# Conditioned linear attention: maxima over the partitions taken by TensorE, blank matmuls, and the preamble placed anew

## What was changed

The four `partition_all_reduce` calls of GpSimd go. In place of each, TensorE transposes the column of partial maxima, VectorE takes the maximum of the row and multiplies the identity by it, and TensorE multiplies a matrix of ones by that diagonal, which puts the maximum on every partition. TensorE also gets matmuls of a zero tile whose results nobody reads: 26 at the start, 10 and 5 in the preamble, and 13, 8, 8 and 19 in the last three slots. The steps of the preamble stand in other slots, or elsewhere in a slot, on every engine. In the main loop, SyncE issues the transpose of k ahead of the store and the load of the gate one slot later, and ScalarE makes `yhat` ahead of `k16`.

```diff
@@ tensor engine
             def turn_cond():
+                fill(ps_o, 10)
                 pe.wait_ge(cols_rdy, 2)
...
             def embed(half, dst):
                 pe.wait_ge(in_emb, 16)
+                if half == 0:
+                    pe.wait_ge(wmax_rdy["v"], 1)
+                    fill(ps_v, 5)
                 pe.wait_ge(bias_rdy["vq"[half]], 1)
...
+            def turn_max_weights(key, dst, first, end):
+                for k in key:
+                    pe.wait_ge(wsum_rdy[k], 1)
+                pe.transpose(dst[0:end - first, 0, :], wmax1[:, first:end], ident[:, :]).then_inc(part_ps[key], 1)
+            def turn_max_out():
+                pe.wait_ge(osum_rdy, 1)
+                pe.wait_ge(gam_rdy, 1)
+                pe.transpose(ps_yT[0:1, 0, :], osum[:, :], ident[:, :]).then_inc(part_ps["o"], 1)
+            def turn_max_bounds():
+                pe.wait_ge(bnd1_rdy, 1)
+                pe.transpose(ps_o[:, 0, :], bnd1[:, :], ident[:, :]).then_inc(part_ps["bnd"], 1)
+            def spread_max(key, dst, n):
+                pe.wait_ge(ones_set, 1)
+                pe.wait_ge(diag_rdy[key], 1)
+                pe.matmul(dst[:, 1, 0:n], ones[0:n, :], diag[key][0:n, 0:n], start=True, stop=True).then_inc(max_ps[key], 1)
+            pe.wait_ge(blank_set, 1)
+            for k in range(FILL):          # FILL = 26
+                pe.matmul(ps_v[:, :, :], blank[:, 0:P], blank[:, :], start=True, stop=True)
+            def fill(dst, count):
+                for _ in range(count):
+                    pe.matmul(dst[:, :, :], blank[:, 0:P], blank[:, :], start=True, stop=True)
+            def fill_tail(count):
+                pe.wait_ge(v32_rdy, B)
+                fill(ps_v, count)
...
                 for b in each(n - 2):      # y of sequence b
+                    if b == B - 1:
+                        fill_tail(8)
...
                 for b in each(n - 3):      # output of sequence b
+                    if b == B - 3:
+                        fill_tail(13)
+                    if b == B - 2:
+                        fill_tail(8)
+                    if b == B - 1:
+                        fill_tail(19)
@@ vector engine
+            def peak_row(key, ps, n):
+                dve.wait_ge(part_ps[key], 1)
+                nc.vector.tensor_reduce(peak[key][0:n, :], ps[0:n, 0, :], AX.X, ALU.max).then_inc(peak_rdy[key], 1)
+                dve.wait_ge(peak_rdy[key], 1)
+                ts(diag[key][0:n, 0:n], ident[0:n, 0:n], peak[key][0:n, :], None, ALU.mult).then_inc(diag_rdy[key], 1)
+            def take_max(key, ps, first, end):
+                dve.wait_ge(max_ps[key], 1)
+                nc.vector.tensor_copy(wmax[:, first:end], ps[:, 1, 0:end - first]).then_inc(wmax_rdy[key], 1)
...
             def out_factor():
-                dve.wait_ge(omax_rdy, 1)
-                link(emb_link, ts(omax[:, :], omax[:, :], TINY, None, ALU.max))
+                dve.wait_ge(max_ps["o"], 1)
+                link(emb_link, ts(omax[:, :], ps_yT[:, 1, 0:1], TINY, None, ALU.max))
...
             def tables():
-                dve.wait_ge(bnd_rdy, 1)
-                link(emb_link, ts(bnd[:, :], bnd[:, :], TINY, None, ALU.max))
+                dve.wait_ge(max_ps["bnd"], 1)
+                link(emb_link, ts(bnd[:, :], ps_o[:, 1, :], TINY, None, ALU.max))
@@ gpsimd
-                nc.gpsimd.partition_all_reduce(wmax[:, first:end], wmax1[:, first:end], P, RMAX).then_inc(wmax_rdy[keys], 1)
...
-                nc.gpsimd.partition_all_reduce(omax[:, :], osum[:, :], P, RMAX).then_inc(omax_rdy, 1)
...
-                nc.gpsimd.partition_all_reduce(bnd[:, :], bnd1[:, :], P, RMAX).then_inc(bnd_rdy, 1)
@@ sync engine, one of the moves
-                for b in once(n - 1):
-                    load_w("o", out_W)
...
+                for b in once(n + 1):
+                    load_w("o", out_W)
```

More of the change, by code:

```diff
@@ L29 @@
 AX = mybir.AxisListType
-RMAX = bass.bass_isa.ReduceOp.max
 P = 128
@@ L98, in cond_attention @@
         wmax1 = sb("wmax1", [P, 4])
+        ones = sb("ones", [P, P])
+        blank = sb("blank", [P, D], F16)
+        peak = {k: sb(f"peak_{k}", [P, 1]) for k in ("v", "kq", "o", "bnd")}
+        diag = {k: sb(f"diag_{k}", [P, P]) for k in ("v", "kq", "o", "bnd")}
         wmax = sb("wmax", [P, 4])
@@ L180, in cond_attention @@
         wmax_rdy = {k: sem(f"wmax_rdy_{k}") for k in ("v", "kq")}
+        part_ps, peak_rdy, diag_rdy, max_ps = ({k: sem(f"{name}_{k}") for k in ("v", "kq", "o", "bnd")}
+                                               for name in ("part_ps", "peak_rdy", "diag_rdy", "max_ps"))
+        blank_set, ones_set = (sem(k) for k in ("blank_set", "ones_set"))
         gw_rdy = {k: sem(f"gw_rdy_{k}") for k in "vkq"}
@@ L185, in cond_attention @@
         ct_ps, cu_rdy, ct_rdy, cs_rdy, emb_ps = (sem(k) for k in ("ct_ps", "cu_rdy", "ct_rdy", "cs_rdy", "emb_ps"))
-        emb_link, coef_rdy, gam_rdy, bet_rdy, bnd1_rdy, osum_rdy, omax_rdy, bnd_rdy, rscale_rdy, tabs_rdy = (sem(k) for k in ("emb_link", "coef_rdy", "gam_rdy", "bet_rdy", "bnd1_rdy", "osum_rdy", "omax_rdy", "bnd_rdy", "rscale_rdy", "tabs_rdy"))
+        emb_link, coef_rdy, gam_rdy, bet_rdy, bnd1_rdy, osum_rdy, rscale_rdy, tabs_rdy = (sem(k) for k in ("emb_link", "coef_rdy", "gam_rdy", "bet_rdy", "bnd1_rdy", "osum_rdy", "rscale_rdy", "tabs_rdy"))
         o_fac_rdy, oscale_rdy, ohi_rdy, osplit_rdy = (sem(k) for k in ("o_fac_rdy", "oscale_rdy", "ohi_rdy", "osplit_rdy"))
@@ L228, in cond_attention @@
         KEYS = "vkq"
+        FILL = 26
         @block.sync
@@ L259, in one @@
                     sp.dma_start(xres[:, b % 4, :], x[b]).then_inc(xres_in[b % 4], 16)
+                for b in each(n - 4):
+                    if b >= 4:
+                        sp.wait_ge(o2_rdy, b - 3)
+                    else:
+                        sp.wait_ge(emb_ps, 2)
+                    sp.dma_start(gate[:, b % 4, :], cond[b].partition_broadcast(P)).then_inc(gate_in[b % 4], 16)
                 for b in once(n + 8):
-                    load_cond()
-                for b in once(n - 4):
-                    load_bias("o", out_b)
+                    load_w("v", Wv)
+                for b in once(n + 5):
+                    load_w("q", Wq)
                 for b in each(n):
@@ L270, in one @@
                     sp.dma_start_transpose(xT[:, b % NXT, :, :], x16[:, b % 2, :, :].rearrange("p l d -> p (l d)")).then_inc(xT_in[b % 2], 16)
+                for b in once(n):
+                    load_bias("o", out_b)
+                for b in once(n + 4):
+                    load_cond()
                 for b in each(n - 2):
@@ L279, in one @@
                     sp.dma_start(xin[:, b % 4, :], x[b]).then_inc(x_in[b % 4], 16)
[L280 to L289, removed]
                 for b in once(n + 3):
                     load_emb()
-                for b in each(n - 5):
-                    sp.wait_ge(o3_rdy, b + 1)
-                    sp.dma_start(out[b], ot[:, b % 2, :]).then_inc(out_done[b % 2], 16)
+                for b in once(n + 1):
+                    load_bias("q", bq)
                 for b in each(n - 1):
@@ L299, in one @@
                     sp.dma_start_transpose(kT[:, b % 2, :, :], k16[:, b % 2, :, :].rearrange("p l d -> p (l d)")).then_inc(kT_in[b % 2], 16)
+                for b in once(n + 8):
+                    load_bias("v", bv)
+                for b in each(n - 5):
+                    sp.wait_ge(o3_rdy, b + 1)
+                    sp.dma_start(out[b], ot[:, b % 2, :]).then_inc(out_done[b % 2], 16)
+                for b in once(n + 6):
+                    load_w("k", Wk)
+                for b in once(n + 1):
+                    load_w("o", out_W)
             slots(one)
@@ L377, in one @@
             def one(n):
-                for b in once(n):
+                for b in once(n + 8):
+                    turn_vectors()
+                for b in once(n + 1):
                     token_bias("q", ps_o)
-                for b in once(n):
-                    embed(0, ps_yT)
                 for b in each(n):
@@ L391, in one @@
                     mm.then_inc(y_ps, 1)
+                for b in once(n + 7):
+                    k_bias()
+                for b in once(n + 3):
+                    turn_max_weights("v", ps_v, 2, 4)
+                for b in once(n + 8):
+                    token_bias("v", ps_yT)
+                for b in once(n + 2):
+                    turn_max_weights("kq", ps_k, 0, 2)
+                for b in once(n + 1):
+                    embed(0, ps_yT)
+                for b in once(n - 2):
+                    turn_max_bounds()
                 for b in each(n):
@@ L402, in one @@
                     mm.then_inc(k_ps, 1)
[L403 to L410, removed]
                 for b in once(n - 1):
                     embed(1, ps_o)
-                for b in each(n - 3):
+                for b in once(n + 3):
+                    spread_max("v", ps_v, 2)
+                for b in once(n):
```

(149 more changed lines are left out.)

## The program it belongs to

```python
B, T, D = x.shape                      # 128, 128, 512
xn = layer_norm(x, norm_g, norm_b)
q = softmax((xn @ Wq + bq).reshape(B, T, H, dh), axis=-1)
k = softmax((xn @ Wk + bk).reshape(B, T, H, dh), axis=1)
v = (xn @ Wv + bv).reshape(B, T, H, dh)
ctx = jnp.einsum('bnhd,bnhl->bhdl', k, v)
y = jnp.einsum('bnhd,bhdl->bnhl', q, ctx).reshape(B, T, D)
scale, shift = jnp.split(silu(emb) @ emb_W + emb_b, 2, axis=-1)
h = layer_norm(y, sn_g, sn_b) * (1.0 + scale) + shift
return x + gate_msa * (silu(h) @ out_W + out_b)      # emb and gate_msa are both cond_1024
```

## Where the time went without the edit

| | |
|---|---|
| time, median of 3 runs | 1653.78 us (1653.71 to 1656.22) |
| the profiled execution, own time | 1651.87 us |
| its span in the profile | 1649.7 us |
| TensorE matmul (PE) busy | 1605.6 us, 97% |
| VectorE (DVE) busy | 1309.0 us, 79% |
| ScalarE (ACT) busy | 1202.8 us, 73% |
| GpSimd (POOL) busy | 1166.3 us, 71% |
| chain of waits that ended last | PE 94%, issue 3%, POOL 1%, DVE 1% |

### One profiled run, no edit

How to read it: one execution, slowest core, us unless ns; L and a number is a source line. 1 busy time by engine, 2 the same in 40 slices (tenths; PEclk the granted TensorE clock), 3 DMA queues, 4 the chain that set the end, 5 groups by cost and what they waited for, 6 DMA issues and landing times.

```text
span 1649.7 us, 41987 instructions
## 1 busy us (share of the span) xinstructions
PE 1605.6 (97%) x14453; PEld 1046.3 (63%) x14453; DVE 1309.0 (79%) x3135; ACT 1202.8 (73%) x2853; POOL 1166.3 (71%) x1175
## 2 busy tenths in 40 slices
PE   6799999999999999999999999999999999999995
PEld 4466666666666666666666666666666666666662
DVE  5588888888888888888788888887888888878873
ACT  5477777777777777777777777777777777777763
POOL 1377777777777777777777777777777777777765
PEclk8899999999999999999999999999999999999998
DMA  6367677676677667667677678577678677677653
GB/s 223 71 135 154 142 159 150 150 157 142 159 153 144 162 147 149 162 138 159 156 140 162 148 148 163 139 157 156 140 155 156 145 160 144 155 160 138 150 124 83
DMA packets 482715, 244.99 MB, mean 149 GB/s; under 512 B 413869, under 2 KB 413897, under 8 KB 482505
## 3 DMA queue, kind: packets, MB, share of 16 engines
q1 hardware_dynamic: 482448, 242.30, 68.5%
q10 hardware_dynamic: 56, 0.01, 0.0%
HBM read 108.02 MB, written 33.55 MB: 86 GB/s over the span
## 4 chain that ended last, share of the span: by engine, by line
PE 94%; issue 3%; POOL 1%; DVE 1%; ACT 0%; DMA 0%; ACTq 0%; POOLq 0%; DVEq 0%
PE ps_k L313 20%; PE ps_v L313 20%; PE ps_q L313 20%; PE ps_o L313 20%; PE ps_cy L313 10%; PE ps_yT L442 3%; PE ps_yT L346 0%; DMA rows<-in_L_cond_emb_b_dram 0%; PE ps_cy L337 0%; POOL w_o L932 0%; POOL w_q L942 0%; POOL s_lo L968 0%; DVE w_lo_v L661 0%; POOL qd L965 0%; ACTq L452 0%
## 5 line engine op out<-in xcount | busy, mean ns | idle before, releaser
L313 PE MATMUL ps_k<-xT,w_hi_k 128*128 128x128 f16 x4096 | 356.8, 219 | 0.0
L313 PE MATMUL ps_k<-xT,w_lo_k 128*128 128x128 f16 x2048 | 349.6, 219 | 0.0
L313 PE MATMUL ps_v<-w_hi_v,xT 128*128 128x512 f16 x1024 | 328.2, 382 | 4.0 <-DVE w_lo_v L661 4.0
L313 PE MATMUL ps_q<-w_hi_q,xT 128*128 128x512 f16 x1024 | 328.5, 382 | 3.3 <-DVE q L763 3.3
L569 ACT ACTIVATE ps_yT<-ps_yT,tabs 128x128 f32<-128x128 f32 x512 | 189.0, 429 | 173.6 <-PE ps_yT L442 171.9
L313 PEld LDWEIGHTS ps_k<-xT,w_hi_k 128*128 128x128 f16 x4096 | 314.8, 98 | 0.8 <-issue 0.8
L543 ACT ACTIVATE ps_k<-ps_k,knb,qk_fac 128x128 f32<-128x128 f32 x512 | 218.9, 427 | 115.1 <-DVE knb L755 115.1
L968 POOL TENSOR_TENSOR s_lo<-w_q,s_hi 128x512 f16<-128x512 f32 x128 | 148.5, 1160 | 194.3 <-ACT s_hi L584 194.3
L845 DVE SCALAR_TENSOR_TENSOR w_q<-w_v,ps_yT 128x512 f32<-128x512 f32 x128 | 88.0, 688 | 153.8 <-ACT w_v L578 153.8
L313 PE MATMUL ps_o<-w_hi_o,s_hi 128*128 128x512 f16 x512 | 196.0, 383 | 10.9 <-POOL s_lo L968 10.9
L313 PEld LDWEIGHTS ps_k<-xT,w_lo_k 128*128 128x128 f16 x2048 | 200.4, 98 | 0.0
(11 more groups left out here) (134 smaller groups left out, 3844.4 us busy)
## 6 DMA issues: line engine op xcount, KB each, us to landing
xin<-in_x_dram SPq DMA_DIRECT2D x128, 256.0 KB, 3.0
xres<-in_x_dram SPq DMA_DIRECT2D x128, 256.0 KB, 3.9
embw<-in_cond_dram SPq DMA_DIRECT2D x128, 256.0 KB, 3.7
out_dram<-w_q SPq DMA_DIRECT2D x128, 256.0 KB, 3.6
embw<-in_L_cond_emb_W_dram SPq DMA_DIRECT2D x1, 2048.0 KB, 15.6
xT<-x SPq DMA_TRANSPOSE x128, 4.1
kT<-k SPq DMA_TRANSPOSE x128, 4.3
qT<-q SPq DMA_TRANSPOSE x128, 3.1
```

Of the source, the lines that this page charges most:

```text
L313: mm = pe.matmul(out_ap, lhsT, rhs, start=(at == 0), stop=(at == total - 1))
```

## Measured

Faster: a run takes 1.2% less time than it did.

The changed kernel takes 1635.35 us (1634.40 to 1635.93, four runs) against 1654.18 us (1653.71 to 1656.22): a ratio of 0.9883, 95% interval 0.9866 to 0.9900, or 18.8 us less. It is faster by over 0.2%, by less than the 30 us forecast.

The account below looks back on a forecast made before the run. The prediction took TensorE to bound the main loop (128 slots, about 1564 us), leaving gains only in the some 86 us of head and tail: 15.9 + 6 + 3 + 5, about 30 us, giving 1624 us, range 1611 to 1639 us.

Parts of the forecast that it names:

- The stretches without work on GpSimd: Head, between first value projection and the one at 83.84 us: three idle GpSimd stretches around reductions, 15.9 us, all won back.
- The first projection and the one at 83.84 us at full clock: Head: projections taking 5.18 and 3.90 us, against 2.59 us at full clock, give back about 3 us with TensorE kept busy.
- The first value projection: Head, ahead of the first projection, whose weights wait for two GpSimd reductions: an estimated 6 us more won.
- The tail: Output products run at half clock, 4.45 instead of 2.59 us; an estimated 5 us won if blank matmuls fit the waits.
- The steps that replace a reduction: Cost set against the gains: some 2 us each, partly off the path, left inside the range.
- The rival: Main loop: new order adds a 0.3 us wait to each of 128 slots, 38 us, ending at 1662 us; chance of slower 0.04.

## Review

### Why the kernel became faster, and why the prediction's sum was too high

The main cause of the gain is that GpSimd no longer stands still around its reductions over the partitions, and the two that count are the last, those of the output weight and of the bounds. With all four put back on GpSimd and the rest of the change kept, the kernel took 1659.06 us instead of 1635.35 us, and the stretch from the first value projection (TensorE's first product of the main loop) to that of slot 3 took 53.9 us instead of 33.97 us. GpSimd's rows in that run list each reduction with 0.4 to 0.7 us, but 5.9 to 6.3 us pass unused ahead of the last three and 7.4 to 7.7 us behind them.

What is won is not an earlier maximum but GpSimd's next step. Its rows before the change (in brackets the idle time ahead of a step):

```profile
46.96 0.38 POOL L904 PARTITION_ALL_REDUCE omax<-osum  x1 [6.19 <-issue]
54.77 1.04 POOL L965 TENSOR_TENSOR qd<-q,qmx 128x512 f32<-128x512 f32 x1 [7.44 <-issue]
...
73.61 0.72 POOL L909 PARTITION_ALL_REDUCE bnd<-bnd  x1 [5.92 <-issue]
81.07 0.59 POOL L978 TENSOR_TENSOR yrs<-yve,minus_half 128x1 f32<-128x1 f32 x1 [6.74 <-issue]
```

The same two steps after it:

```profile
50.92 1.05 POOL L1041 TENSOR_TENSOR qd<-q,qmx 128x512 f32<-128x512 f32 x1
...
68.18 0.56 POOL L1052 TENSOR_TENSOR yrs<-yve,minus_half 128x1 f32<-128x1 f32 x1 [1.41 <-DVE yve L822]
```

Both steps lay on the chain that ended last. VectorE had finished `qmx` at 49.31 us and `yve` at 72.41 us, so they ran 5.5 and 8.7 us after their inputs; now they run 0.1 us after them (50.84 and 68.09 us). Together that is 14.1 us, against the 16.2 us by which the stretch shrank. The maximum of the bounds itself comes no sooner: VectorE used it 5.0 us after it had the partial maxima before the change (69.34 to 74.37 us), and 6.8 us after it now (62.49 to 69.30 us).

The Trainium skill (GPSIMD Engine Reference, section "Instruction dispatch") says that the first call to a freshly loaded kernel of GpSimd pays a load of about 6 us that no instruction of a profile shows. The wait ahead of each reduction agrees with that figure, but that it is such a load no row here proves: from 55.3 to 61.0 us, in the silence ahead of one reduction of the run with all four put back, the core's DMA queues list no packet. TensorE's route for these small maxima, from the transpose to the product on all partitions, took 1.6 us for v (18.50 to 20.14) and 2.2 us for k and q (24.45 to 26.68). The Trainium skill (GPSIMD Engine Reference, section "Engine selection") names GpSimd for reductions along the partitions. Here the measurement decides for TensorE.

TensorE's maxima without the new order of the preamble were not tried, so what that order gives or costs by itself stays open.

The forecast added four gains to 29.9 us; the profiled spans differ by 16.4 us. Its terms, one by one:

**The stretches without work on GpSimd, 15.9 us forecast.** Right in the cause, and near in size in part by luck. The forecast took three silent stretches of the chain between the first value projection and the one at 83.84 us and expected all of them back. The chain before the change has four more of over 1 us there, around the same two reductions:

```profile
47.40 2.48 issue
...
67.93 4.53 issue
...
72.48 1.13 issue
...
74.42 1.48 issue
```

All seven make 25.6 us. Without them other work bounds the path: in the changed kernel the chain goes through VectorE's list, the bounds among it, from 57.3 to 71.6 us. The stretch shrank by 16.2 us, and 2.4 us of that is the first projection at a higher clock (5.18 to 2.75 us), which the forecast had in another term; so this term came to 13.8 us. The forecast also took the stretch for two slots, which need at most 24.4 us of TensorE. There are three, 36.7 us when full; the first ones are not, and TensorE is now busy for 31.4 of the 33.97 us, so little is left to win there.

**The first projection and the one at 83.84 us at full clock, about 3 us forecast.** Right. The rows that the forecast named make 3.9 us and not 3 (5.18 and 3.90 against 2.59 us each); 3.7 us came (2.75 and 2.59 us), as the granted clock over the stretch rose from 0.81 to 1.00. The blank matmuls of the preamble have no part in these 3.7 us: without them the two projections took 2.75 and 2.59 us as well.

**The first value projection, 6 us earlier forecast.** This is the step that failed. It came 5.48 us later, at 39.16 instead of 33.68 us, an error of 11.5 us, which is most of the 13.5 us by which the sum was too high. The forecast took the two reductions of the weights as the wait to be won, and did not look at what the new order puts in their place. Even in the old order the term was too large, since TensorE waited only 3.97 us for the weights:

```profile
33.68 0.61 PE L313 MATMUL ps_v<-w_hi_v,xT 128*128 128x512 f16 x1 [3.97 <-DVE w_lo_v L661]
```

- Before the change no row shows that the reduction for v held anything up: its partial maxima ended GpSimd's wait at 11.15 us, and VectorE formed the factors of v at 17.32 us without waiting for it. After it the maximum of v is turned behind other products in TensorE's list, and the factors come at 20.37 us. Those of k come at 27.01 instead of 28.89 us, only 1.9 us earlier, although their partial maxima were complete at 16.3 us.
- VectorE's steps on x now stand behind those factors: its first statistics of x run at 22.85 instead of 16.51 us, and the first transpose of x is issued at 29.66 instead of 24.45 us.
- The load of the output weight, 1 MB, is now issued 0.87 us ahead of that transpose, and the transpose took 9.37 us to land. With this load alone moved behind it, every early transpose landed within 5.1 us, the first projection started at 36.31 us, and the kernel took 1632.44 us.

So 2.85 of the 5.48 us are shown to be the load. The other 2.6 us are read from the trace and were not tried alone: with the load moved, the projection starts right behind the embedding product (the one with `emb_W`) on TensorE, which ends at 36.65 us in the changed kernel and ended at 29.71 us before the change.

**The tail, 5 us forecast.** Right, in size and cause. The tail, from the last transpose behind a full slot to the end, is 4.7 us shorter, and without the blank matmuls of the tail alone the kernel took 1641.26 us, 5.9 us more. The first output product starts at 1606.8 us with them and without them, behind GpSimd. The blanks make it run at full clock (granted clock 1.00 instead of 0.51), a matmul of 512 columns every 0.22 us instead of 0.43 us, and the two products after it then start 2.5 and 4.1 us sooner. The Trainium skill (TensorE: Matmul & The Clock Gate, section "Wait — 56ns, not 53.3ns?") gives 215.7 and 426.7 ns for such matmuls at 2.4 and 1.2 GHz. The trace agrees with both.

**The steps that replace a reduction, some 2 us each.** About right for the two shortest routes, 1.6 us for v and 2.2 us for k and q. For the bounds it was 6.8 us, as above, since VectorE's part of the route stands in its list behind steps of the main loop. They were left inside the range, where the place of these steps in the queues should have been a term of the sum.

**The rival, a new wait of 0.3 us in every slot.** It did not come: a full slot takes 12.23 us, 12.22 us before.

The blank matmuls of the preamble, which the forecast did not price by themselves, are worth nothing here: without all 41 the kernel took 1634.91 us, against 1635.35 us. The fp32 products of the value bias behind them took 3.67 us, and 6.41 us without them, but what follows waits for VectorE and then for the transpose of x. Whether the blanks pay once the load of the output weight is out of that transpose's way was not tried.

### What to carry to other kernels

Price a rarely used operation of GpSimd by the silence around it, not by its listed time, and look at what was ready and waiting behind it. Add up every silent stretch of the chain, and ask which work bounds the path once they are gone. When a change takes out a wait and also orders the preamble anew, follow the first useful step through every queue in its new order, the DMA queue too: a large load issued just ahead of a small transfer that everything waits for can give part of the gain back. Blank matmuls paid in this tail, where without them an output product at half clock stood on the chain that ended last, and not in this preamble, where another engine's list and a DMA were the limit behind them.

### What was not expected of the hardware

- GpSimd stands still after a reduction for longer than before it: 7.4 to 7.7 us against 5.9 to 6.3 us, in three cases each, with the reductions put back into the changed kernel. Why, no row shows.
- A transpose by DMA issued 0.87 us behind a load of 1 MB took 9.37 us to land (8.3 and 8.0 us in two other traces with the same order), and at most 5.1 us with the load behind it.
- Matmuls of a tile of zeros hold TensorE's granted clock up: it was 1.00 during the output products of the tail with them, and 0.51 to 0.61 without them.
